# Decay attention: the mask of later tokens as a GpSimd product in SBUF in place of a bf16 matmul per PSUM bank

## What was changed

The matmul with `later` is gone, and the last of the matmuls of the log decays closes the bank. ScalarE's exponential is then no longer 0 at later tokens, and may be large there; VectorE's multiply first takes the minimum with 2.0. GpSimd multiplies the result in place by a table of ones and zeros (`earlier`, made once), one product of 128x512 f32 for each pair of heads and chunk, 64 in all, and TensorE's product with the values waits for GpSimd in place of VectorE. The sequences of all five engines are other ones. TensorE's, VectorE's, ScalarE's and SyncE's hold the same steps in another order (1436, 1454, 1437 and 508); GpSimd's grows from 1248 to 1344 steps by 96 letters v.

```diff
+DECAY_MOST = 2.0
...
+        earlier = sb("earlier", [P, HALF])
...
         turns = {
             "tensor": (
-                "prabbcarbbabbprapppubpppcacrppbcpbrcbacrpapabcaabbrcaarabcbabcccbarccabcrrbrbabaarcbawcbarbacrarbrcp"
...
+                "abpcarabbbbcbpapbrrpppappabrbrppcccupbprcpacabcacbarbbbaarcabccrcaabcacrabbbrwcrrbaccarrraarcbbbrbac"
...
             "pool": (
-                "yyyaabcayccsaacbcbbayybsbacysasycaaybassccacaaasaaassassaccasaccasbbssbbsybybaascssbybbsbaasbaacsss"
...
+                "yyycccbbbaasyybbabycaabaasaasasysabysycsyassssccbssscbbbabbbasaccsybscacasscysayassscbcassyayascsssa"
...
                     for t in range(T):
                         col = 2 * P * slot + HALF * t
                         for i, g in enumerate(pairs):
-                            pe.matmul(B[i][:, col:col + HALF], lct3[rows3[i], by_t[t]],
-                                      nsel[rows3[i], 2 * g + slot, :], start=False, stop=False,
-                                      skip_group_check=True)
-                for i, g in enumerate(pairs):
-                    s.by_tensor.mark(pe.matmul(
-                        B[i][:], ident_b[:], const["later"][:].unsqueeze(1).broadcast_to([P, 2 * T, HALF]),
-                        start=False, stop=True, skip_group_check=True), "dec", c, g)
+                            ins = pe.matmul(B[i][:, col:col + HALF], lct3[rows3[i], by_t[t]],
+                                            nsel[rows3[i], 2 * g + slot, :], start=False,
+                                            stop=(slot == 1 and t == T - 1), skip_group_check=True)
+                            if slot and t == T - 1:
+                                s.by_tensor.mark(ins, "dec", c, g)
+                for g in pairs:
                     ring.free_at((s.name, "dec", c, g), s.by_scalar, "dec", c, g)
...
                 for g in pairs:
-                    on.wait_ge(*s.by_vector.at("att", c, g))
+                    on.wait_ge(*s.by_pool.at("kept", c, g))
...
-                        mark(dve.tensor_tensor(s.att[g], s.att[g], ring[s.name, "att", c, g][:], ALU.mult),
-                             "att", c, g)
+                        mark(dve.scalar_tensor_tensor(s.att[g], s.att[g], DECAY_MOST, ring[s.name, "att", c, g][:],
+                                                      ALU.min, ALU.mult), "att", c, g)
...
+            def attn1_back(c, k):
+                if c == 0 and k == 0:
+                    on.wait_ge(setup_act, 1)
+                    back.by_pool.mark(pool.tensor_scalar(earlier[:], const["later"][:], 1.0, None, ALU.is_lt), "earlier")
+                    on.wait_ge(*back.by_pool.at("earlier"))
+                if k in (0, 1):
+                    for g in (2 * k, 2 * k + 1):
+                        on.wait_ge(*back.by_vector.at("att", c, g))
+                        kept = back.att[g].rearrange("p (n i) -> p n i", i=HALF)
+                        back.by_pool.mark(pool.tensor_tensor(
+                            kept, kept, earlier[:].unsqueeze(1).broadcast_to([P, 2 * T, HALF]), ALU.mult), "kept", c, g)
```

More of the change, by code:

```diff
@@ L406, in build @@
             "tensor": (
-                "prabbcarbbabbprapppubpppcacrppbcpbrcbacrpapabcaabbrcaarabcbabcccbarccabcrrbrbabaarcbawcbarbacrarbrcp"
-                "crabcubccubwuwlacwcrbuucrruauurwwwawuuuuwaucbbrwawrbrbbarwcwururaawcuwbcwruawrwbcurrbwuacuauucwcrwba"
-                "rrwuwrrbcauucwararawuucwrwrawcrauabbaauwaurwbawwuuawrcawuuuccauuwarwcwawraauruaubwbwbauawbuccabcaura"
-                "uawwbcuubacuawbrrcrnabwbcwwwuuwuaabauwucwwcucbwaabarwauabbawwacuurrabuauwwawcuauwruccuwwaawuuwbuuauw"
@@ L411, in build @@
[L411 to L420, removed]
@@ L421, in build @@
-                "ottvoovltovtotvvllvvvlovollololooooo"
+                "abpcarabbbbcbpapbrrpppappabrbrppcccupbprcpacabcacbarbbbaarcabccrcaabcacrabbbrwcrrbaccarrraarcbbbrbac"
+                "rpabcacububwwburcwuuracuubrwacawcuwwuubuuawrbwcarrwuabwrwcraaucwwuurcbuwrucbwwrwcubcbuauraabrwcurlra"
+                "rwwwaaruacurcaarbuwawuucrwwrawurbwaauubaawrruuuwwawuuuawarbccurwwwcuaccawraabauwubwabucwabucrbacawuw"
+                "rbcucuburaruaabwwcwaruabcuauawwabawuwrubwaawcubwcbauabwuawocanubwaruawuwbawcaluwuacwaubucrwcuwuwuauu"
@@ new lines, in build @@
+                "rwbcawbrcwucwaabwnbuubbcubwuwarbcwwrouwucuabbuwucaawwbcwcuucuwuuruwbrcbwbwcwbucbcauwubwcbaubwcruawba"
+                "uacrwbacbuaacbwubrrcrwcauracuwbcwwuburaaucbcwrubauacbwwabcaacucbaawbbcawccbubcuwbrauubbaawwacccucbra"
+                "cmwubraabwwaacuubcccarrcbbuamwabaubwruawwbaacarucucabwbcbwwbcwarrcuacwcbrabwcarububwbacuwurcuabawrca"
+                "bcwcbcburcaabuwbcnabwbuwcaubacwaabarbruruuuwcuraacwbbucwwwuaaucwuawcubwabrcabwuacwcaurbcuwwacruamuma"
+                "cwawramuwwuwmcuucuacucauuwwmrwrwruruanbwbuanmuwurmwawwmrmuucnwrnuabcmwtwuwwtwnwumuntttwumtuwtwwtttnu"
@@ new lines, in build @@
+                "ttwnvuuvvwvmntmutuvwwwtmvtutnmttnuvmnlwwtvuunwntmllwvvtmutlntwvwutvttumlmunuutowlvuvwoowvvuuunovotvo"
+                "wmlntnlwuutwlmtnwltwllttotvuvuwnvmwouunmwvvlvtwmuwmwtolmotowluountmwotntmuwwntwttuunmtvwtmmvtvtmnntv"
+                "mttmvlvtttmntlllnnoltmtttnvmnvotnnnltvmtvvnvvovtnotmovvnntltvtomvtnrmmllttotlolvllnltvmmntmnvmnmvtvm"
+                "ovttmottltntotolnntltomvvnovnvtttnotvovttmmmmtvntmotvmvnotnlvmtlvtmvlnltttomtlotmnomnmootlnmttnvnvmv"
+                "omvvtnnntltttvvtltovlvmntvttnovltnnvllnotttltontmvlvtvltvottmtlovotvtotlovvtvttlvlotvtlvttotltlvvvot"
@@ L422, in build @@
+                "ttvtolvotovtoltvlvvvvlolovlloolooooo"
             ),
             "vector": (
[L424 to L437, removed]
@@ L438, in build @@
-                "ltvvotttlllottvtvottvotvvovtollvvlovlvovlvoolloowooolo"
+                "yyyabcabcxabcxyppybybbpyarabprprppppwbparpbcpbcapcbacaaycccbyabbrybaarycbrbabrcarcubycaarcarbcracrbc"
+                "rbyrbracayrabbrcbarpcbcauayubruabuwcrwbaccuwuurcuwwbruuwywcuawuwrbuawrbuabwrcawcawrbwrcuruaucawurwwr"
+                "rbucwcabbwcruuwraucrrauwrwabuawaaucacrrucwwauruuwwarrbwaacrurauuawuwwwawuawuuuawwarbcbwauarbwacbcaua"
+                "bcwbuuawuruaucbawwuarcbcrwwbauwcubucuuaaacbbwawcwwbaabuwauwwaubacaburwcwrubacrwauacuarawuwwawaubawur"
@@ new lines, in build @@
+                "bcuuucawcuuwcwbuuabwwurawbubwcarubwcbrbcuuwwaubwwwbawrbruccuuauwbbcwaubwcuruwucwbucwacawubcwwbuccabu"
+                "wububrcurbwbawcauacwarubwcwbcarcurbaaurucuuwbacwwacbwbruuawbcbaucacbbabacabcawcuwcwcbbabuarwcubcburc"
+                "abacubawcraccbbaawucwwruaauuaawcrbcabwwcuabbarcuawwcbauauwbwrcaurcbbwaacbwcrrbcacwurbauwbcbrcabcruua"
+                "uwcbawbcrawubuwccbucabarawrbbcwacbuuacubuawwbarcawubuawwuaabwcucbumwawcamwcuwaubwubrbacrmcbaucrwuuar"
+                "abcwcawruwumcaaucmwwuwuamnuaucnrcuuawaruwcmwrnwrmwrruwununuwuarwnabwmuwwucburauucwtwnwwmtmwtnmtwmtun"
@@ new lines, in build @@
+                "tuwtmtwutwttwtnwunvtmvuuttvnvuvmttuwwwumvulnmltnwtwvlttwmvmuutntwvmvlwlunnvltwtntvolmtwutuomuouulvnv"
+                "ruvwowuonovwuovunutwvltuomltnwutlmtwnwtltwtvmvuvnnwmwtumuvnvulvwmuowwotlwwoltwomltuttmmumtntwumwtwtn"
+                "vntmntttttvvmmvtnvovlttlnomtltlmlttonomltnlmvntnmtvnvvvnnttmnvovovvontvotvtmntltnvtltmltltnlmmnvnmnv"
+                "tomtlvmotvvtvoottlmolntonlttnmntomonotmmvvtttmvnnntotvvvomttmlnvtlmottmvtltlmtvnvltmvvnottmommtonlot"
+                "mtltlnnonmtovnnvttvmnnvtovvltvttlotvtlntnvnlnmtvtvnvmllototlttnotlvtmvuttvtovmottvovltltlootvtvvlltv"
@@ L439, in build @@
+                "ttvvtlotltltotvtvottoovvtvvolotlvwvvvllvlovooolloooloo"
             ),
             "scalar": (
[L441 to L454, removed]
@@ L455, in build @@
-                "vovttvlvtoooltootvvvvovllolvllolooooo"
+                "abcabcxbabpbpbaprbppparppbrpwaccbacarbrcacbabbabacccrcarbarbcbabacbcbmacracrrrrabrubacbbcacrararbbcc"
+                "rraubucrauccbwrwcaubwuubuuwwwrawbrcbuuuwuaurrwbawcwarwcawbruuaccwcuwurbauwccwawrbrruubrurcaunrwrraow"
+                "ubwawcawacuaararwuurcwuuwrawccwbraabruwaawuuubwuawrwuucacucuarwwwaauwbawbaaubwcbarawuuucaubcabrwbacw"
+                "wabuuucuawrubalaaarbwbauwcwrucawcubwuawawwbuwaburabbcwracbuaucwubuwaawarwbuwbauucrauaucwcwwrcwauuuuu"
@@ new lines, in build @@
+                "cwwacwcbrwcabwububcabuwbwruuwwwbrurruubuwwcwucbacbwabuuwuucrwwbuwaaccwwcccbubuarubauwbwuawabcbaucbbu"
+                "wrcwrabcaccuraabcrcubwuwawwauubwuarucbubcabcbaawwamcbbaccwcucburawabacbwbcurrauucaacwabcurmbabacwccu"
+                "wnwbawuauabbabcawcbrubracwaubacwcurwwuccrbbaaraauwrrcwcubbwbrcacwarbwccarabbbauwuwcbbuucuabcbawwabca"
+                "oacwcubrubabbrwcuaucwucbwrcaaaucubuwwubcucwbauwcwaurawawcaubcaucbnwababuarwrcwcbuwuawabaaaurcumucmww"
+                "wwucauumurrcwuaacrrwwuwuumwwunuancmmawuwuwwunmwmuunwutwwwwtutnmmtwutnutwlmwutnwtttuwtumtwwvtuvumtvtu"
@@ new lines, in build @@
+                "nnwvpvvwmtnnmmttuwnutvwlttvtuwunlpmwnwlvuwlvtvtvwutnttmmumllnuutwoouvvuwowlwunvvouuvvuotrtwnlotunmlu"
```

(35 more changed lines are left out.)

## What the kernel has to compute

```python
def _L1_attn_ref(x, norm_w, Wq, Wk, Wv, Wbeta, bbeta, Wig, big, Wog, bog, Wout, bout):
    ...
    beta, ig, og = (gate(Wbeta, bbeta), gate(Wig, big), gate(Wog, bog))
    scale = 1.0 / math.sqrt(DH)                     # 8 heads of DH = 16
    ...
    def step(M, inp):
        q_t, k_t, v_t, f_t, g_t, o_t = inp
        M = M * f_t[..., None, None] + g_t[..., None, None] * scale * (k_t[..., :, None] * v_t[..., None, :])
        y_t = jnp.einsum('bhd,bhde->bhe', q_t, M) * o_t[..., None]
        return (M, y_t)
    _, yT = jax.lax.scan(step, M0, (qT, kT, vT, fT, gT, oT))
    ...
    return jnp.einsum('bld,ed->ble', y, Wout) + bout
```

## The kernel as it stood

| | |
|---|---|
| median of 3 runs | 1242.23 us (1237.0 to 1251.89) |
| profiled execution, its own time | 1236.83 us |
| span of that execution in the trace | 1234.7 us |
| mean granted TensorE clock | 0.967 |
| TensorE busy | 1066.9 us (86%) |
| VectorE busy | 1033.4 us (84%) |
| ScalarE busy | 877.4 us (71%) |
| GpSimd busy | 646.3 us (52%) |
| chain that ended last | VectorE 28%, TensorE 23%, GpSimd 14%, ScalarE 13%, SyncE's queue 9%, issue 8% |

### Profiler output for the unedited kernel

One profiled execution on the slowest core, in us unless ns is written; L12 is line 12 of the kernel. 1 busy time (PEld: TensorE's weight loads), 2 busy tenths in 40 slices (PEclk: granted clock), 3 DMA queues, 4 the chain that ended last, 5 costly groups with the idle time before them and its releaser, 6 DMA issues.

```text
span 1234.7 us, 37987 instructions
## 1 busy us (share of the span) xinstructions
PE 1066.9 (86%) x14403; PEld 852.5 (69%) x14432; DVE 1033.4 (84%) x3439; ACT 877.4 (71%) x1512; POOL 646.3 (52%) x679
## 2 busy tenths in 40 slices
PE   2867888889879988888888899989989999899996
PEld 1534777778767776676777677878667777777775
DVE  6989888988878889898888888786897898978774
ACT  4466889667756767667678688678866876668673
POOL 1156876778767787788777653323253254310000
PEclk8887999999989999999999999989999998999999
DMA  9202454634444343224543332121210010100000
GB/s 292 62 31 65 117 130 108 126 90 112 116 105 115 102 109 90 81 86 92 118 110 106 89 83 61 40 70 34 57 35 20 19 47 21 28 17 5 20 11 28
DMA packets 172949, 94.02 MB, mean 76 GB/s; under 512 B 98539, under 2 KB 163206, under 8 KB 172646
## 3 DMA queue, kind: packets, MB, share of 16 engines
q1 hardware_dynamic: 115958, 35.84, 12.8%
q0 software_dynamic: 16384, 33.59, 10.0%
q10 hardware_dynamic: 40432, 22.17, 6.3%
HBM read 25.98 MB, written 45.61 MB: 58 GB/s over the span
## 4 chain that ended last, share of the span: by engine, by line
DVE 28%; PE 23%; POOL 14%; ACT 13%; SPq 9%; issue 8%; DMA 3%; ACTq 0%; POOLq 0%; DVEq 0%
POOL rows L1915 9%; SPq L1980 9%; PE bank L759 4%; POOL y_in L1931 3%; DVE x L1138 2%; PE bank L820 2%; PE bank L806 2%; PE bank L839 2%; PE bank L970 2%; POOL rstd_head L1886 1%; DMA u_xp<-rows 1%; PE bank L775 1%; DVE store L1625 1%; ACT store L1811 1%; PE bank L883 1%
## 5 line engine op out<-in xcount | busy, mean ns | idle before, releaser
L1915 POOL DMA_INDIRECT rows<-store,r_slot x256 | 258.9, 1011 | 111.1 <-issue 72.3
L1931 POOL DMA_INDIRECT y_in<-ys,r_result x256 | 260.9, 1019 | 102.2 <-issue 69.4
L759 PE MATMUL bank<-u_xp,w_hi 128*128 128x128 f16 x2432 | 225.4, 223 | 26.1 <-DMA u_xp<-rows 14.0
L759 PEld LDWEIGHTS bank<-u_xp,w_hi 128*128 x2432 | 191.2, 100 | 40.2 <-issue 33.8
L759 PE MATMUL bank<-u_xp,w_lo 128*128 128x128 f16 x1216 | 217.2, 223 | 0.0
L759 PEld LDWEIGHTS bank<-u_xp,w_lo 128*128 x1216 | 121.4, 100 | 0.1
L581 PE MATMUL bank<-heads_store,w_hi 128*128 128x512 f16 x256 | 81.4, 401 | 1.1 <-ACT u_y_even L1756 0.6
L1875 POOL TENSOR_SCALAR ve_last<-mv_last 128x4 f32<-128x4 f32 x16 | 3.2, 198 | 139.2 <-DVE mv_last L1095 139.1
L1138 DVE SCALAR_TENSOR_TENSOR x<-y_in,r_weight,x 128x128 f32<-128x128 f32 x256 | 72.6, 346 | 1.3
L1699 ACT ACTIVATE heads_store<-bank,sc 128x512 f32<-128x512 f32 x64 | 43.0, 679 | 19.7 <-PE bank L581 18.0
L581 PE MATMUL bank<-heads_store,w_lo 128*128 128x512 f16 x128 | 50.9, 398 | 0.0
(11 more groups left out here) (432 smaller groups left out, 3337.7 us busy)
## 6 DMA issues: line engine op xcount, KB each, us to landing
ys<-u_y_even ACTq DMA_DIRECT2D x38, 256.0 KB
ys<-u_y_odd ACTq DMA_DIRECT2D x38, 256.0 KB
u_xp<-rows SPq DMA_TRANSPOSE x304
x<-x_dram SPq DMA_DIRECT2D x16, 256.0 KB, 5.6
rows<-store,r_slot POOLq DMA_INDIRECT x256
y_in<-ys,r_result POOLq DMA_INDIRECT x256
out_dram<-x SPq DMA_DIRECT2D x16, 256.0 KB
rows<-blank SPq DMA_DIRECT2D x48, 64.0 KB
```

Of the source, the lines that this page charges most:

```text
L759: ins = pe.matmul(B[:, of_block[j]], of_expert(wp, e, F16, part, which), xp_rows[:, xp, of_block[j]], start=(n == 0 and j == 0), stop=(n = ...
L1915: pool.indirect_dma_start(row_dram[g], bass.IndirectOffsetOnAxis(route.slot[g][:, i, t:t + 1].bitcast(U32), 0), rows[:, groups[g].first * ...
L1931: pool.indirect_dma_start(fetch.y[i][:, t, k, :], None, y_dram[g], bass.IndirectOffsetOnAxis(route.result[g][:, k, t0 + t:t0 + t + 1].bitc ...
```

## Expected

From about 720 us to the end TensorE was taken as the bound, with VectorE close behind. 12 us gained from the freed matmuls, less 1 us for waits on GpSimd, gave 1242 to 1231 us, range 1214 to 1251.

## On the chip

The edit cost 2.8% of the run time.

The changed kernel takes 1278.21 us (median of 10 runs, 1268.98 to 1288.62) against 1240.99 us for the kernel before in the same session (10 runs, 1234.46 to 1251.89): a ratio of 1.0285, 95% interval 1.0249 to 1.0321. It is slower by about 37 us. The profiled execution took 1273.8 us by its own time.

What follows compares the result with a forecast made beforehand.

Steps and rivals of the forecast that it cites:

- VectorE gains and loses nothing: Decay attention: VectorE's multiply of 680 ns becomes a scalar_tensor_tensor, nearest row 678 ns, so no change in VectorE's time.
- The product's own price: 64 new products on GpSimd in the decay attention: 0.7 to 1.5 us each, 45 to 95 us in all.
- The hop over GpSimd: Extra step between VectorE's multiply and TensorE's product with the values: mostly hidden by the new sequences, 1 us given back.
- slower side: 32 products with the values each waiting about 1.2 us for in-order GpSimd: 38 us, 1261 us; slower by over 1%: 0.14.
- 60% of the freed 19.5 us reach the end: Masking matmuls removed from TensorE in the decay attention: 12 us of their 19.5 us shorten the kernel.

## Review

### Why the prediction was wrong

The prediction was 1231 us, 11 us faster than before, with 1214 to 1251 as the range; measured were 1278.2 against 1241.0 us.

**The main cause.** GpSimd's 64 new products, 128x512 f32 in SBUF, stop VectorE. Beside one, a VectorE instruction with both operands in SBUF stands still: one multiply that takes 0.69 us took 3.37 us beside two products of 2.51 us together. VectorE's busy time rose from 1033.4 to 1069.9 us with the same 3439 instructions. With the product and TensorE's wait for it left out the kernel took 1231.8 us; with the product writing into buffers that nothing reads, and nobody waiting for it, 1276.0 us; added in that way to the kernel before, it raised 1240.0 to 1275.5 us. The Trainium skill's page "SBUF — State Buffer", section "Who interferes with whom", states that VectorE and GpSimd share a pair of SBUF ports, and that a VectorE instruction with two SBUF inputs contends with a GpSimd instruction that reads SBUF, while one with at most one SBUF input outside the two-port modes does not. The traces agree: the SBUF-by-SBUF multiply went from 689 to 1256 ns on average, the one with an operand in PSUM stayed at 680 and 678 ns.

**"VectorE gains and loses nothing": the step that failed.** This term of the sum was put at zero, and it was 36.5 us of VectorE's time. The step compared the changed instruction's own duration, and there it was right (680 and 678 ns). It did not ask what the new GpSimd instructions do to VectorE's other instructions. The trace of before could not show it, since GpSimd had no instruction of this size there. The right question was at hand: 64 products of about a microsecond, beside an engine that is busy 82 to 86 us of 100.

**The product's own price** was estimated at 0.7 to 1.5 us; it is 1.27 us at the median, 1.34 us on average. Right, and it didn't matter by itself: with GpSimd given 64 small operations of 1.03 us in place of the products the kernel took 1234.3 us.

**The hop over GpSimd** was held to be mostly hidden, and priced at 1 us; it was also named as the one way to a slower kernel, with 1261 us. It was nearly hidden: TensorE's waits for the small operation in place of the product added 2.5 us to 1231.8 us, within the intervals. In the changed kernel TensorE's waits that ended on a product came to 2.3 us, though the chain that ended last passes through four products (4.97 us) close to the end. So the forecast had a slower side in view, but with a mechanism that does next to nothing.

**"60% of the freed 19.5 us reach the end": mis-sized, they were none.** In the same new order the kernel took 1228.2 us with the masking matmul and all the old operations, and 1231.8 us without the matmul and without any product; the ratios to the kernel before, 0.9917 (0.9886 to 0.9949) and 0.9919 (0.9881 to 0.9956), can't be told apart. TensorE's busy time fell by only 6.5 us between these two profiles (1073.8 to 1067.3), not 19.5, so the matmuls that stay took 13 us more, beside a lower granted clock: a mean of 0.952 in place of 0.967, where the two levels of 1.2 and 2.4 GHz count as 0.5 and 1. The execution profiled without the matmul took 1237.8 us, above its median; by the medians over all executions the clock was 0.962 in place of 0.969. From the first exponential of the decays to the end TensorE was also idle longer, 46.4 us in place of 34.8. TensorE bounds this stretch only in part, as the prediction allowed: the chain that ended last lies on it for 44% of the stretch and on VectorE for 37%, in the new order with the old operations. So two readings stand: the missing work lowers the clock and the matmuls that stay take up what was freed, or waits on VectorE and ScalarE keep the time, and TensorE, with less to do, idles more at a lower clock. That the gain is absent is shown; no run tells the two apart.

**What the prediction left out on the other side:** the new order of the five sequences is itself worth 13 us by the medians (1241.3 to 1228.2 us with the old operations), 10 us by the ratio. It was taken as nothing.

The sum, from medians: 1241 us, minus 13 for the order, plus 4 (within noise) for the masking matmul gone and the minimum added, plus 44 for the product, plus 2 (within noise) for TensorE's wait on it, is 1278 us. Of the product's 44 us, VectorE's stretches are 37; the rest goes along with a still lower TensorE clock (0.962 without the product, 0.934 with it on unused buffers, medians over all executions), which I read as a consequence of the stalls and have not isolated.

### What to carry to other kernels

Before you move elementwise work to an idle GpSimd, list the VectorE instructions that run beside it: here 36 of them, which read two operands from SBUF or go with one from SBUF to SBUF, paid 37 us beside 64 products, and those with an operand in PSUM paid nothing. Free time on GpSimd (48% of the span) was no free capacity beside a VectorE that is busy 84% of it. And taking matmuls off a kernel in which TensorE is the busiest engine need not give a gain equal to their busy time, here 19.5 us that gave none: measure the change with the work removed and nothing put in its place.

### What the runs showed of the hardware

- GpSimd's product of 128x512 f32 with a broadcast operand took 1.27 us at the median; the multiply of that shape on VectorE takes 0.69 us.
- The stall isn't only a wait for the product that runs. The multiply that took 3.37 us was recorded as starting 0.30 us ahead of the first of two back-to-back products and ended 0.56 us after the second, so it gave way to both. GpSimd's spans are rough in a profile, and the order in which the two really started can't be read from them.
- One-operand VectorE instructions are hit too when they go from SBUF to SBUF: the tensor_scalar of 128x96 f32 rose from 235 to 522 ns on average. The Trainium skill's page "SBUF — State Buffer", section "Who interferes with whom", states that tensor_scalar, copy and cast can enter a two-port mode which contends, when their operands meet its conditions; the trace agrees. VectorE's statistics of 128x128 f32, which read one operand from SBUF, were not hit: four that ran beside products took 0.277 to 0.288 us, and their median is 0.276 us.
- The other direction is there as well, but smaller: 13 of the 64 products took 1.32 to 2.25 us against the median of 1.27 us. In each of them a VectorE instruction with both operands in SBUF was already under way when the product started, or started beside it.
- A pow of 128x4 numbers on GpSimd, 64 times at 1.03 us, did not raise VectorE's busy time (1033.6 us without, 1033.4 us with it). A long GpSimd span alone is not what blocks.
